# Perceiver stack on one core: two of four tiles of expert choices built on GpSimd, and VectorE's evacuations begun behind the other two

### What is the reference?

```python
def _L0_ffn_ref(x, controller, f1, f2, bias):   # ne = 16 tokens a group, 16 x 4 expert slots
    grouped = x.reshape(x.shape[:-2] + (-1, ne, d))
    logits = jnp.einsum('...btd,des->...btes', grouped, controller)
    logits = logits + tie
    perm = (logits == jnp.max(logits, axis=-3, keepdims=True)).astype(x.dtype)
    sel = jnp.einsum('...btd,...btes->...besd', grouped, perm)
    inner = jax.nn.relu(jnp.einsum('...besd,desf->...besf', sel, f1) + bias)
    inter = jnp.einsum('...besf,esfd->...besd', inner, f2)
    out = jnp.einsum('...besd,...btes->...btd', inter, perm)
```

### What does the change do?

GpSimd builds `permb` for tiles 2 and 3, behind its four `rows_low`; VectorE builds tiles 0 and 1 and goes on to its readouts, and the two copies to `permx` come behind the last of these. The choices have a semaphore for each engine.

```diff
+        def spread_choice(eng, tt, name):
+
+            inc(eng.tensor_tensor(permb[:, tt, :, :], permn[:, tt, :].unsqueeze(2).to_broadcast([P, E, 8]),
+                                  gmask[:, :].unsqueeze(1).to_broadcast([P, E, 8]), ALU.mult), name)
...
                 inc(pool.tensor_tensor(rows_low[:, tt, :], LN[:, tt, :], rows_high[:, tt, :].bitcast(F32),
                                        ALU.subtract), "rows_low")
+
+            pool.wait_ge(*readout("permt", 0))
+            for tt in (2, 3):
+                spread_choice(pool, tt, "permb_p")
...
             for tt in range(NT):
-                pe.wait_ge(sem("permb"), tt + 1)
+                pe.wait_ge(sem("permb_d" if tt < 2 else "permb_p"), tt % 2 + 1)
                 pe.wait_ge(sem("rows_low"), tt + 1)
...
             dve.wait_ge(sem("gmask"), 3)
-            for tt in range(NT):
-                inc(dve.tensor_tensor(permb[:, tt, :, :], permn[:, tt, :].unsqueeze(2).to_broadcast([P, E, 8]),
-                                      gmask[:, :].unsqueeze(1).to_broadcast([P, E, 8]), ALU.mult), "permb")
+            for tt in (0, 1):
+                spread_choice(dve, tt, "permb_d")
+            sel_out(dve, "d", dve.tensor_copy)
             dve.wait_ge(sem("permt"), 1)
             dve.wait_ge(sem("first0"), 4)
             permt_gp = permt.rearrange("p (a r t) -> p a r t", r=2, t=NE)
             for r in range(2):
                 inc(dve.tensor_copy(permx[r * E:(r + 1) * E, :, r * NE:(r + 1) * NE], permt_gp[:, :, r, :]), "permx")
-            sel_out(dve, "d", dve.tensor_copy)
             dve.wait_ge(*filled("sel3", 3))
             inc(dve.memset(inner, 0.0), "first0")
```

### Where does the old version spend its time?

One profiled execution on the slowest core, in us unless ns is written; L12 is line 12 of the kernel. 1 busy time (PEld: TensorE's weight loads), 2 busy tenths in 40 slices (PEclk: granted clock), 3 DMA queues, 4 the chain that ended last, 5 costly groups with the idle time before them and its releaser, 6 DMA issues.

```text
span 1183.4 us, 35099 instructions
## 1 busy us (share of the span) xinstructions
PE 1139.0 (96%) x16121; PEld 857.7 (72%) x16122; DVE 621.7 (53%) x979; ACT 433.0 (37%) x824; POOL 331.6 (28%) x362
## 2 busy tenths in 40 slices
PE   8988999989899999999999999999999999999896
PEld 5533454579689789788788888888888888856573
DVE  2011259554512655655655655555664565486667
ACT  1010153214233434543533533443443534435342
POOL 0000000014000243434344333424424343355412
PEclk9899999999999999999999999999999999999898
DMA  9999981243101101101100200200200111320000
GB/s 364 375 415 406 393 319 44 106 181 132 58 18 59 38 20 60 38 20 58 40 20 25 73 20 25 73 20 25 71 22 25 38 38 40 117 76 2 20 2 36
DMA packets 27619, 115.73 MB, mean 98 GB/s; under 512 B 2504, under 2 KB 3016, under 8 KB 22352
## 3 DMA queue, kind: packets, MB, share of 16 engines
q1 hardware_dynamic: 27472, 113.50, 25.9%
HBM read 112.44 MB, written 1.05 MB: 96 GB/s over the span
## 4 chain that ended last, share of the span: by engine, by line
PE 89%; DVE 5%; DMA 4%; issue 2%; ACT 1%; SPq 0%; DVEq 0%; ACTq 0%
PE SB L431 50%; PE SB L422 7%; PE SC L1202 6%; PE SB L1231 4%; DMA R<-in_ctx_t 3%; PE SB L1267 2%; PE SC L1011 2%; PE SC L987 1%; PE SB L987 1%; PE SB L1088 1%; PE SB L1075 1%; PE SC L1194 1%; PE SB L1250 1%; PE SB L1275 1%; PE SB L415 1%
## 5 line engine op out<-in xcount | busy, mean ns | idle before, releaser
L1715 ACT COPY R<-SB 64x512 f32<-64x512 f32 (+1 forms) x224 | 116.3, 519 | 190.9 <-PE SB L431 189.0
L431 PE MATMUL SB<-high,whigh 128*128 128x512 f32 (+2 forms) x512 | 180.4, 352 | 1.1 <-ACT Z L444 1.1
L1518 DVE TENSOR_REDUCE LN<-SC 128x64 f32<-128x768 f32 x128 | 116.6, 953 | 121.7 <-PE SC L1202 121.6
L431 PE MATMUL SB<-high,wlow 128*128 128x512 f32 (+2 forms) x512 | 178.5, 349 | 0.0
L431 PE MATMUL SB<-low,whigh 128*128 128x512 f32 (+2 forms) x512 | 177.0, 346 | 0.0
L431 PE MATMUL SB<-wlow,high 128*128 128x512 f32 (+1 forms) x416 | 165.5, 398 | 0.0
L431 PE MATMUL SB<-whigh,high 128*128 128x512 f32 (+1 forms) x416 | 164.3, 395 | 0.0
L431 PE MATMUL SB<-whigh,low 128*128 128x512 f32 (+1 forms) x416 | 164.0, 394 | 0.0
L736 POOL TENSOR_TENSOR added<-LN 128x768 f32<-128x768 f32 x32 | 58.7, 1834 | 251.1 <-ACT LN L1747 251.1
L736 POOL TENSOR_TENSOR added<-Z 128x768 f32<-128x768 f32 x32 | 58.6, 1833 | 243.8 <-ACT Z L1747 243.8
L431 PEld LDWEIGHTS SB<-high,whigh 128*128 128x128 f32 x512 | 97.0, 189 | 13.5 <-issue 1.4
(11 more groups left out here) (234 smaller groups left out, 1852.1 us busy)
## 6 DMA issues: line engine op xcount, KB each, us to landing
R<-in_ctx_t SPq DMA_DIRECT2D x32, 1024.0 KB, 6.5
R<-in_ctx SPq DMA_DIRECT2D x8, 3072.0 KB
R<-in_ctx_t SPq DMA_DIRECT2D x16, 644.0 KB, 7.0
R<-in_f SPq DMA_DIRECT2D x4, 2048.0 KB, 15.3
R<-in_f SPq DMA_DIRECT2D x1, 8192.0 KB, 24.9
R<-in_ctx_t SPq DMA_DIRECT2D x12, 512.0 KB, 3.6
R<-in_Wk SPq DMA_DIRECT2D x3, 1024.0 KB, 9.8
R<-in_Wv SPq DMA_DIRECT2D x3, 1024.0 KB, 8.1
```

The costliest lines, as they stand in the source:

```text
L431: last = pe.matmul(out_, lhs[a][:, k, :], rhs[b][:, k, :], start=n == 0, stop=n == 3 * NC - 1)
L1518: inc(dve.tensor_reduce(tops[:, r * T:(r + 1) * T], sc_head[:, :, r, 0:6 * T].rearrange("p g (a q) -> p q g a", q=T), AX.XY, ALU.max), "ha ...
L1715: last = act.copy(keys[nu][64 * half:64 * half + 64, pairs, first * P:first * P + full], src[:, :, 0:full])
```

### What were the times without the change?

| what | value |
|---|---|
| median time | 1183.1 us |
| the profiled execution | 1185.86 us, span 1183.4 us |
| TensorE busy | 1139.0 us (96%) |
| VectorE busy | 621.7 us (53%) |
| ScalarE busy | 433.0 us (37%) |
| GpSimd busy | 331.6 us (28%) |
| chain that ended last | PE 89%, DVE 5%, DMA 4% |
| mean granted clock of TensorE | 0.987 |
| products of chosen rows (L1062) | 239.25 to 251.61 us of the span |

### What happened to the run time?

The kernel needs nearly the same time, 0.48% less.

The kernel after took 1176.9 us (median of 6 runs, 1175.73 to 1178.92) against 1182.93 us before (6 runs, 1180.43 to 1184.92): 6.0 us less, ratio 0.9952 with a 95% interval of 0.9940 to 0.9963. The forecast was 1179.0 us, range 1177.6 to 1181.2.

The account below looks back on a forecast made before the run. Where the change acts, TensorE was taken to be held by VectorE. 2.9 us (earlier start) + 1.4 (clock) - 0.2 (given back) = 4.1 us, from 1183.1 to 1179.0 us, range 1177.6 to 1181.2.

Parts of the forecast that it names:

- The gap: Before the second tile of chosen rows: TensorE goes on near 241.4 instead of 244.28, some 2.9 us earlier.
- GpSimd's two tiles: Third and fourth tiles of choices, ready by 242.8 to 243.4 and 243.8 to 245.0; nothing to perhaps 0.3 us given back.
- The way to the other side: GpSimd takes some 4.5 us a tile with both operands spread; TensorE ends the stage near 252.7, kernel 1184.2 us.
- The two copies and the clearing behind them: On VectorE, copies moved before a clearing first used at 256.64, where VectorE had idled 2.62 us: free.
- The clock: After the gap: no fall of TensorE's granted clock expected, seven products at 0.43 us become 0.23, another 1.4 us.

### Why the prediction missed its range, and what of it held

**The main cause.** TensorE was held between the first and the second tile of chosen rows, because VectorE read no bank out until it had built four tiles of choices and made two copies. The distance between the two products fell from 3.33 to 0.39 us, and the products behind lost 1.61 us less to a halved clock: the stage went from 13.34 to 8.79 us in the traces, 4.55 us of the 6.0 us that the medians show. Filling that gap of the old kernel with throwaway TensorE work, and nothing else, made it 3.1 us faster (1.9 to 4.3) although the second tile came no earlier: that is the clock's part. Holding VectorE 3.7 us in the new kernel opened the gap again and made it 4.4 us slower.

**The gap: right.** The prediction took 2.9 us for the earlier start of the second tile, from the end of VectorE's second tile of choices plus one readout. It was 2.94 us.

**GpSimd's two tiles: right, and 0.2 us too careful.** They were costed at 1.04 to 1.6 us each, from two kinds of GpSimd product of the same size, and 0.2 us was taken off the gain for products that might wait for them; they took 1.05 us each beside VectorE's readouts, and no product waited. The way to the other side, GpSimd needing 4.5 us a tile, did not come; no GpSimd product of this size in the old trace had taken that long (4.55 us was that of 128 x 2048, four times as large). The two copies and the clearing behind them were free where they went, as forecast: VectorE still idled 2.00 us before its next use.

**The clock: the term that was mis-sized, and the step that failed.** The prediction expected another 1.4 us because seven products would start 0.23 us apart and no longer 0.43. It read this from one execution and took it for what every execution pays. In that same pair of traces it was 1.61 us, as two more products ran in part at the low clock; in the runs, filling the gap was worth 3.1 us (1.9 to 4.3), while opening it again by 3.7 us cost 4.4 us by the medians and 5.1 by the ratios, which leaves 0.7 to 1.4 us for the clock. The fall has no fixed size: 3.4 us long in the old kernel's trace, 6.8 us long with the gap reopened by 3.7 us, where it cost 2.8 us, and absent after a gap of 2.50 us in the kernel with GpSimd's tiles but the copies not moved. Over many executions the mean granted clock was 0.9914 to 0.9916 in 46 runs of the old kernel and 0.9938 to 0.9940 in 11 of the new one. The difference of 0.0024, of 1180 us, is an estimate of 2.8 us of TensorE's work at most, over the whole program and not in this stage alone, and a part of it falls where TensorE does not hold the end. With 2.94 us for the gap and 3.1 us for the clock the sum would be 6.0 us, the one measured first. The Trainium skill, TensorE: Matmul & The Clock Gate, What's actually happening, says that the block which sets this clock watches activity on a time base of its own that does not start again with the kernel. The traces agree in so far as a gap of 2.29 us was followed by a fall and one of 2.50 us was not, and as 31 executions of the old kernel on one chip had mean clocks from 0.987 to 0.996; what decides in a single execution they do not show.

**The range: too narrow for what is known.** Its lower end, 1177.6, lay 1.4 us under the forecast, too little for a clock term of 1.4 us that the filled gap put at 3.1. How much of the 6.0 us is the change and how much the spread of a few runs is not settled: on another chip the same new kernel was 4.1 us faster than the old one (2.5 to 5.7), beside 5.7 us by ratio (4.4 to 7.1) at first. The two intervals meet between 4.4 and 5.7 us, and the second measurement alone would have borne the forecast's 4.1 us out. The new trace's span is 8.7 us shorter, though the stage gave 4.55: a second fall of the clock, at 1105 to 1112, stands in the old kernel's trace and not in the new one's. It stood also in the old kernel with its two copies moved, in an execution as slow (1185.4 us beside 1185.9), so it belongs to slow executions and need not be in the median. It was absent when the new kernel's later work was delayed by throwaway products to its old place, so earlier time alone is not what removed it. Yet a mean clock of 0.990 or less came in 17 of 77 executions of kernels with the gap and in none of 31 without: the gap seems to bear on more than its own stage. By what path was not found, and that cause stays open.

**Why both halves were needed.** Dividing the choices alone gave 1.8 us (0.5 to 3.2), moving the two copies alone 1.7 us (0.2 to 3.0). These intervals are wide; the traces are sharper. The idle gap of 2.94 us became 2.50 us with the choices divided, 2.29 us with the copies moved, and went away only with both. (The stage was 2.07, 0.62 and 4.55 us shorter; of the 2.07 us some 1.6 us are a fall of the clock that this one execution did not have.) With the choices divided and the copies left in front, the copies ran beside GpSimd and took 2.44 us in place of 0.59, and VectorE began its first readout only 0.46 us sooner after the stage's first product than before (3.73 against 4.19). The Trainium skill, SBUF — State Buffer, Who interferes with whom, says that a VectorE copy in its two-port mode and a GpSimd instruction shut each other out for a whole instruction, and that a VectorE instruction with one SBUF input at most and outside that mode does not contend. The traces agree: each of those copies ended just behind a GpSimd instruction (243.35 behind 243.20, and 244.42 behind 244.28), while readouts from PSUM kept 0.69 us beside GpSimd.

### What carries over to other kernels?

When an engine must both prepare operands and empty the buffers of TensorE's ring, let it prepare only what the next tile needs and begin emptying; hand the rest to an engine whose time is free, and price a closed gap by its length plus a clock term that is a spread, not a number. Before work goes to GpSimd, look at what VectorE does at that moment: readouts from PSUM pass unhindered, copies within SBUF do not, so move those away in the same change. VectorE's own tiles of choices, products of two operands in SBUF, do not either: beside GpSimd's low parts one took 1.77 us, alone 0.68 us, and such a tile still stands ahead of the first readout in the new kernel. A stage's length between two fixed instructions gives the size of such a change far more sharply (4.55 us) than the medians of a 1180 us kernel, whose runs spread by 3 to 6 us.

### What did the runs show of the hardware that was not expected?

- Two VectorE copies of 64 x 256 float32 within SBUF took 0.59 us with GpSimd idle and 2.44 us beside GpSimd's products; a readout of 128 x 512 from PSUM took 0.69 us either way, and a GpSimd product of 128 x 512 with both operands spread took 1.05 us beside it, about as long as with one (1.04 us).
- VectorE's product of 128 x 512 from two SBUF operands took 0.68 us with GpSimd idle and 1.77 us beside GpSimd's products of the same size.
- With TensorE idle for 2.94 and 2.29 us before the second tile the granted clock fell to 0.50 some 1.1 and 1.5 us after it went on, and with 3.70 us 0.8 us before; with 2.50 us it did not fall. The falls lasted 3.4 us twice and 6.8 us once.
- Clearings of 128 x 768 float32 on VectorE, each waiting for the one before, started 0.93 us apart, 0.70 us of work and 0.23 us of idle time.
